# A macaron block on eight cores: rebuilding the opening of the first stage

### What does this kernel compute?

```python
def ffn(x, weight, aux_weight1, aux_weight2, bias):
    h = x @ weight @ aux_weight1 @ aux_weight2
    return tanh(h + bias)

def attn(x, Wq, bq, Wk, bk, Wv, bv, Wo, bo):
    Q, K = elu(x @ Wq + bq) + 1, elu(x @ Wk + bk) + 1
    value = x @ Wv + bv
    KV, Ksum = sum(K * value, axis=1), sum(K, axis=1)
    V = Q * KV[:, None, :] / (Q * Ksum[:, None, :] + 1e-6)
    return gelu(V @ Wo + bo)

x = x + 0.5 * ffn(layernorm(x), ...)
x = x + attn(layernorm(x), ...)
x = x + 0.5 * ffn(layernorm(x), ...)
```

### What does the change do?

PT is computed on all eight PSUM banks at once, first for the left halves of Wt's columns and then for the right, so A1 is loaded before each left half-chunk and the right halves follow. M's upper half is accumulated on eight banks as A2 arrives; its lower half is done in eight units, with the transposes of the first four normalised blocks between them. ScalarE and VectorE share the evictions. The bias rows BF and BO are loaded after the first tiles of x, and Wq two steps into the stage (j = 2) instead of before it (j = -1). On GpSimd the issue of Wk and Wv now stands ahead of the first reciprocal deviations. The first norm moves from VectorE to ScalarE, and the feed-forward runs five steps ahead instead of six. On ScalarE the second norm now stands ahead of tanh within a step.

```diff
+    BANK = [PP[i // 2][:, 512 * (i % 2): 512 * (i % 2) + 512] for i in range(6)] + [psT[i].bitcast(F32) for i in range(2)]
+
+
+    def mbank(u):
+        return BANK[u if u < 6 else u - 4]
...
-        s.dma_start(out=BF, in_=brow_d["bfn"].partition_broadcast(128)).then_inc(s_const, 16)
-        s.dma_start(out=BO, in_=brow_d["bo"].partition_broadcast(128)).then_inc(s_const, 16)
...
         load_x(0)
+        s.dma_start(out=BF, in_=brow_d["bfn"].partition_broadcast(128)).then_inc(s_bf, 16)
         s.wait_ge(s_a2[NCH - 1], 16)
         load_x(1)
         load_x(2)
+        s.dma_start(out=BO, in_=brow_d["bo"].partition_broadcast(128)).then_inc(s_bo, 16)
...
         for c in range(NCH):
-            load_chunk(W1, wt_d, c, s_w1[c])
             load_chunk(W2, a1_d, c, s_w1[c])
+            g.dma_start(out=W1[:, D * c: D * c + 512], in_=wt_d[128 * c: 128 * c + 128, 0:512]).then_inc(s_w1[c], 16)
+        for c in range(NCH):
+            g.dma_start(out=W1[:, D * c + 512: D * c + D],
+                        in_=wt_d[128 * c: 128 * c + 128, 512:1024]).then_inc(s_wh[c], 16)
         for c in range(NCH):
             load_chunk(W3, a2_d, c, s_a2[c])
...
+        def rstd_act(i, b, ready, freed, done):
+            m, r = mv[i][b % 4], rs[i][b % 4]
...
-        rstd_ln1(0)
-        rstd_ln1(1)
-        g.wait_ge(p_pt, 8)
+        g.wait_ge(p_pt, 16)
         load(W1, wk_d, s_wk)
         load(W2, wv_d, s_wv)
-        for j in range(-7, NB):
-            if 0 <= j + 9 < NB:
-                rstd_ln1(j + 9)
-            if 0 <= j + 6 < NB:
-                rstd_act(j + 6, v_s2, a_n2, g_r2)
-            if j == -1:
-                g.wait_ge(p_m, 8)
+        for b in range(4):
+            rstd_act(1, b, v_s1, a_n1, g_r1)
+        for j in range(-5, NB):
+            if 4 <= j + 8 < NB:
+                rstd_act(1, j + 8, v_s1, a_n1, g_r1)
+            if j + 5 < NB:
+                rstd_act(2, j + 5, v_s2, a_n2, g_r2)
+            if j == 2:
+                g.wait_ge(p_m, 16)
                 load(W3, wq_d, s_wq)
...
+        for h in range(2):
+            for c in range(NCH):
+                if h == 0:
+                    t.wait_ge(s_w1[c], 32)
+                else:
+                    t.wait_ge(s_wh[c], 16)
+                for m in range(NCH):
+                    if h == 1 and c == 0:
+                        t.wait_ge(a_pt if m % 2 == 0 else v_pt, m // 2 + 1)
+                    ins = t.matmul(out=BANK[m], lhsT=W2[:, D * c + 128 * m: D * c + 128 * m + 128],
                                    rhs=W1[:, D * c + 512 * h: D * c + 512 * h + 512],
                                    start=(c == 0), stop=(c == NCH - 1))
+                    if c == NCH - 1:
+                        ins.then_inc(p_pt, 1)
...
+        for c in range(NCH):
+            t.wait_ge(s_a2[c], 16)
+            for u in range(8):
+                if c == 0:
+                    t.wait_ge(a_pt if u % 2 == 0 else v_pt, 4 + u // 2 + 1)
+                ins = t.matmul(out=BANK[u], lhsT=pt_block(c, u // 2),
+                               rhs=W3[:, D * c + 512 * (u % 2): D * c + 512 * (u % 2) + 512],
+                               start=(c == 0), stop=(c == NCH - 1))
                 if c == NCH - 1:
-                    ins.then_inc(p_pt, 1)
-        for m in range(3, NCH):
-            t.wait_ge(a_pt, m - 2)
-            for h in range(2):
-                for c in range(NCH):
-                    ins = t.matmul(out=PP[m % 3][:, 512 * h: 512 * h + 512],
-                                   lhsT=W2[:, D * c + 128 * m: D * c + 128 * m + 128],
-                                   rhs=W1[:, D * c + 512 * h: D * c + 512 * h + 512],
-                                   start=(c == 0), stop=(c == NCH - 1))
-            ins.then_inc(p_pt, 1)
-        for m in range(NCH):
-            pair = PP[(NCH + m) % 3]
-            if m < 3:
-                t.wait_ge(a_pt, NCH + m - 2)
+                    ins.then_inc(p_m, 1)
...
+        def product_unit(u):
+            if u < 6:
+                t.wait_ge(a_m if u % 2 == 0 else v_m, u // 2 + 1)
             else:
-                t.wait_ge(a_m, m - 2)
-            for h in range(2):
-                for c in range(NCH):
-                    if m == 0 and h == 0:
-                        t.wait_ge(a_pt, c + 1)
-                        t.wait_ge(s_a2[c], 16)
-                    ins = t.matmul(out=pair[:, 512 * h: 512 * h + 512],
-                                   lhsT=Vb[c // 4][:, D * (c % 4) + 128 * m: D * (c % 4) + 128 * m + 128],
-                                   rhs=W3[:, D * c + 512 * h: D * c + 512 * h + 512],
-                                   start=(c == 0), stop=(c == NCH - 1))
+                t.wait_ge(a_m if u % 2 == 0 else v_m, 4 + u // 2 - 2 + 1)
...
+        for u in range(8):
+            product_unit(u)
+            if u % 2 == 1 and u >= 3:
+                u1_transpose(u // 2 - 1)
+        u1_transpose(3)
...
+        for j in range(-5, NB):
             k, q = j // 4, j % 4
             if j == 0:
                 t.wait_ge(s_wk, 16)
                 t.wait_ge(s_wv, 16)
-            if 0 <= j + 6 < NB:
-                ffn1(j + 6)
-            if 0 <= j + 7 < NB:
-                u1_transpose(j + 7)
+            if j + 5 < NB:
+                ffn1(j + 5)
+            if 4 <= j + 6 < NB:
+                u1_transpose(j + 6)
...
+        def norm1(b):
+            a.wait_ge(g_r1, b + 1)
+            if b >= 2:
+                a.wait_ge(p_t1, b - 1)
+            a.activation(out=U[b % 2], in_=XR[(b // 4) % 3][:, D * (b % 4): D * (b % 4) + D], func=AF.Identity,
+                         bias=rs[1][b % 4][:, 2:3], scale=rs[1][b % 4][:, 1:2]).then_inc(a_n1, 1)
...
+        norm1(0)
+        norm1(1)
+        for u in range(0, 8, 2):
+            m = 4 + u // 2
+            a.wait_ge(p_m, 2 * m + 1)
+            a.activation(out=Mb[:, D * m: D * m + 512], in_=mbank(u), func=AF.Copy).then_inc(a_m, 1)
+            if u in (2, 4):
+                u1_out(u // 2 - 1)
+                norm1(u // 2 + 1)
+        u1_out(2)
+        u1_out(3)
...
-        for j in range(-7, NB):
+        for j in range(-5, NB):
             k, q = j // 4, j % 4
-            if 0 <= j + 6 < NB:
-                tanh1(j + 6)
+            if 0 <= j + 4 < NB:
+                norm2(j + 4)
+            if 4 <= j + 7 < NB:
+                norm1(j + 7)
+            if 4 <= j + 6 < NB:
+                u1_out(j + 6)
+            if j + 5 < NB:
+                tanh1(j + 5)
             if j >= 0:
                 k_out(k, 2 * q)
-            if 0 <= j + 7 < NB:
-                u1_out(j + 7)
-            if 0 <= j + 5 < NB:
-                norm2(j + 5)
             if 0 <= j + 4 < NB:
                 u2_out(j + 4)
...
-        for j in range(-9, NB):
+        for h in range(2):
+            for m in range(1, NCH, 2):
+                v.wait_ge(p_pt, NCH * h + m + 1)
+                v.tensor_copy(out=Vb[m // 4][:, D * (m % 4) + 512 * h: D * (m % 4) + 512 * h + 512],
+                              in_=BANK[m]).then_inc(v_pt, 1)
+        for m in range(4):
+            v.wait_ge(p_m, 2 * m + 2)
+            v.tensor_copy(out=Mb[:, D * m + 512: D * m + D], in_=BANK[2 * m + 1]).then_inc(v_m, 1)
+        for b in range(4):
+            stats1(b)
+        for u in range(1, 8, 2):
+            m = 4 + u // 2
+            v.wait_ge(p_m, 2 * m + 2)
+            v.tensor_copy(out=Mb[:, D * m + 512: D * m + D], in_=mbank(u)).then_inc(v_m, 1)
+        v.wait_ge(s_bf, 16)
+
+        for j in range(-5, NB):
             k, q = j // 4, j % 4
-            if 0 <= j + 8 < NB:
-                norm1(j + 8)
-            if 0 <= j + 6 < NB:
-                bias1(j + 6)
-            if j + 9 < NB:
-                stats1(j + 9)
-            if 0 <= j + 6 < NB:
-                resid1(j + 6)
+            if j + 5 < NB:
+                bias1(j + 5)
+            if 4 <= j + 8 < NB:
+                stats1(j + 8)
+            if j + 5 < NB:
+                resid1(j + 5)
+                stats2(j + 5)
             if j >= 0:
                 k_feature(k, 2 * q)
                 kv_product(k, 2 * q)
-            if 0 <= j + 6 < NB:
-                stats2(j + 6)
```

More of the change, by code:

```diff
@@ L70, in build_program @@
     sem = nc.alloc_semaphore
-    s_const = sem("s_const")
+    s_const, s_bf, s_bo = sem("s_const"), sem("s_bf"), sem("s_bo")
     s_w1 = [sem(f"s_w1_{c}") for c in range(NCH)]
+    s_wh = [sem(f"s_wh_{c}") for c in range(NCH)]
     s_a2 = [sem(f"s_a2_{c}") for c in range(NCH)]
@@ L84, in build_program @@
     p_q, p_t3, p_o, p_f2 = (sem(n) for n in ("p_q", "p_t3", "p_o", "p_f2"))
-    a_pt, a_m, a_t1, a_th1, a_n2, a_t2, a_kr = (sem(n) for n in ("a_pt", "a_m", "a_t1", "a_th1", "a_n2", "a_t2", "a_kr"))
+    a_pt, a_m, a_n1, a_t1, a_th1, a_n2, a_t2, a_kr = (sem(n) for n in ("a_pt", "a_m", "a_n1", "a_t1", "a_th1", "a_n2", "a_t2", "a_kr"))
     a_q, a_ln, a_w, a_g, a_n3, a_th2 = (sem(n) for n in ("a_q", "a_ln", "a_w", "a_g", "a_n3", "a_th2"))
```

(115 more changed lines are left out.)

### Where does the old version spend its time?

The page is one execution under the profiler, slowest core; times in us unless marked ns, Lnnn a source line. Parts: engine busy times, 40 slices in busy tenths (PEclk is TensorE's granted clock), DMA queues, the critical chain, the costliest instruction groups (busy, mean ns, idle before and its releaser), DMA issues.

```text
span 1664.2 us, 25252 instructions; the slowest of 8 cores (1655.0 to 1664.2 us)
## 1 busy us (share of the span) xinstructions
PE 1508.5 (91%) x7936; PEld 718.8 (43%) x7936; DVE 1159.8 (70%) x1874; ACT 980.8 (59%) x1263; POOL 321.6 (19%) x544
## 2 busy tenths in 40 slices
PE   3948699999999999999998899998899999899986
PEld 1424354454455445444443344444444444444433
DVE  0146677777777777777446778778777877877776
ACT  0324455555565565555557777766777776677742
POOL 3023222222222222222000011111111111111110
PEclk9989899999999999999999999999999999999988
DMA  9845333333332333331273033322333332223212
GB/s 154 207 70 143 99 114 127 127 127 127 127 108 95 127 127 103 108 119 53 102 196 108 14 114 127 126 74 93 113 115 114 127 127 76 96 108 115 89 64 89
DMA packets 35490, 185.16 MB, mean 111 GB/s; under 512 B 3360, under 2 KB 3360, under 8 KB 27168
## 3 DMA queue, kind: packets, MB, share of 16 engines
q1 hardware_dynamic: 27744, 168.88, 28.9%
q0 software_dynamic: 7616, 14.68, 5.9%
HBM read 114.34 MB, written 83.89 MB: 119 GB/s over the span
## 4 chain that ended last, share of the span: by engine, by line
PE 65%; ACT 14%; issue 9%; DVE 7%; DMA 3%; DVEq 2%; POOL 1%; ACTq 0%; POOLq 0%; SPq 0%
PE pp L276 35%; PE pp L269 25%; PE psT L282 4%; ACT rr L509 4%; ACT er L501 3%; ACT rr L502 2%; DVE tr L678 2%; DMA W<-A 2%; ACT tr L538 2%; DVEq L567 1%; DVE tr L697 1%; ACT rr L515 1%; DVE vb L666 1%; ACT L538 1%; DMA xr<-x 1%
## 5 line engine op out<-in xcount | busy, mean ns | idle before, releaser
L276 PE MATMUL pp<-u2f,W 128*128 128x512 bf16 x3072 | 696.7, 381 | 12.1 <-DVE tr L678 8.2
L269 PE MATMUL pp<-Mb,uf 128*128 128x512 bf16 x2048 | 470.2, 384 | 47.5 <-ACT uf L441 42.0
L276 PEld LDWEIGHTS pp<-u2f,W 128*128 128x128 bf16 x3072 | 295.0, 98 | 341.6 <-issue 20.1
L269 PEld LDWEIGHTS pp<-Mb,uf 128*128 128x128 bf16 x2048 | 201.4, 99 | 295.6 <-issue 61.7
L449 ACT ACTIVATE tr<-tr 128x1024 f32<-128x1024 f32 x64 | 67.7, 1057 | 337.6 <-DVE tr L591 337.6
L269 PE MATMUL pp<-W,vb 128*128 128x512 bf16 x1024 | 246.1, 396 | 14.4 <-DVE tr L697 12.9
L201 POOL TENSOR_SCALAR rs<-mv 128x1 f32<-128x1 f32 x128 | 43.5, 340 | 799.6 <-DVE mv L568 799.6
L565 DVE BATCH_NORM_STATS2 bst<-xr 128x6 f32<-128x512 f32 x192 | 131.7, 686 | 57.1 <-DMA xr<-x 55.4
L269 PEld LDWEIGHTS pp<-W,vb 128*128 128x128 bf16 x1024 | 102.6, 102 | 146.3 <-issue 41.2
L282 PE MATMUL psT<-ibf,u 128*128 128x128 bf16 x1536 | 119.1, 222 | 44.9 <-DVE uf L673 44.9
L608 DVE SCALAR_TENSOR_TENSOR er<-er,rr 128x512 f32<-128x512 f32 x128 | 88.1, 689 | 80.7 <-ACT rr L474 80.5
(11 more groups left out here) (49 smaller groups left out, 1562.5 us busy)
## 6 DMA issues: line engine op xcount, KB each, us to landing
xr<-x SPq DMA_DIRECT2D x16, 2048.0 KB, 12.6
y1sp<-xr SPq DMA_DIRECT2D x16, 2048.0 KB, 6.4
xr<-y1sp SPq DMA_DIRECT2D x16, 2048.0 KB, 10.2
out<-xr SPq DMA_DIRECT2D x64, 512.0 KB, 2.6
u2sp<-u2f SPq DMA_DIRECT2D x16, 1024.0 KB, 5.7
u2f<-u2sp SPq DMA_DIRECT2D x16, 1024.0 KB, 12.2
W<-A POOLq DMA_DIRECT2D x16, 256.0 KB, 29.5
W<-Wt POOLq DMA_DIRECT2D x8, 256.0 KB, 17.7
```

The source lines that it names most:

```text
L269: ins = t.matmul(out=pair[:, 512 * h: 512 * h + 512], lhsT=lhs[:, lcols(c): lcols(c) + 128], rhs=rhs[:, D * c + 512 * h: D * c + 512 * h + ...
L276: ins = t.matmul(out=bank, lhsT=w[:, D * d + 128 * c: D * d + 128 * c + 128], rhs=fm[:, TILE * d: TILE * d + TILE], start=(d == 0), stop=( ...
```

### What were the times without the change?

| what | value |
|---|---|
| time, median of 3 runs | 1663.79 us |
| the profiled execution's own time | 1665.78 us |
| its span (slowest core) | 1664.2 us |
| TensorE (PE) busy | 1508.5 us, 91% |
| VectorE (DVE) busy | 1159.8 us, 70% |
| ScalarE (ACT) busy | 980.8 us, 59% |
| GpSimd (POOL) busy | 321.6 us, 19% |
| PE busy in the first 200 us | 129.2 us |
| PE busy from 200 to 780 us | 580.0 us |

### What was expected?

TensorE is busy from 200 to 860 us, so only that part's start can move; the opening is limited by GpSimd behind its own weight loads. Terms -6 + 10 + 3 - 4 = +3 us gave 1667 us, range 1650 to 1682.

### What happened to the run time?

Slower: a run takes 0.91% more time than it did.

| | before | after |
|---|---|---|
| time, median | 1663.51 us | 1680.61 us |
| ratio to before, 95% interval | | 1.0091, 1.0051 to 1.0131 |
| span of the profiled slowest core | 1664.2 us | 1680.0 us |
| mean granted TensorE clock, that core | 0.971 | 0.963 |

The change makes the kernel 17.1 us slower by the medians, 1.0%; the ratio puts it at 0.9%. The loss comes from the first 300 us: from 300 to 860 us TensorE is busy for all of the 560 us in both kernels, and in their last 664 us it is busy 598.34 and 597.00 us.

The account below looks back on a forecast made before the run.

Parts of the forecast that it names:

- both waits: Opening: TensorE stands 13.63 us behind the Wk and Wv loads and 12.94 us behind Wq; both stay.
- block 0 would stand behind the first one: Opening: block 0's deviation waits behind Wk and Wv, so work done before 101.69 comes after; about plus 10 us.
- Its split: Work moved behind the Wk and Wv wait: first feed-forward product 3.6 us, half of M's lower-half units 6.9 us.
- longer steps, less the shorter lead: Prologue: second norm ahead of tanh lengthens steps from about 7 to 9 us; shorter lead returns most; plus 3.
- the loads would land at 96: Opening: Wk and Wv, issued earlier, fill a 6 us gap in the DMA engines and land near 96; minus 6 us.
- its way to end slower: Half rows of Wt cost as much as whole: Wk, Wv some 13 us later; with Wq's wait fully exposed, 1684 us.
- 11 of the 15 us of the stop behind the query weights would remain: Wq at j = 2: two steps of about 11.3 us partly hide 12.94 plus 2.2 us slow restart; minus 4.
- the two terms that were to give time back: Opening: earlier landing of Wk and Wv, minus 6 us, and Wq partly hidden at j = 2, minus 4 us.

### Why the time rose, and where the prediction held

The kernel's opening waits for a drain on GpSimd. GpSimd issues the loads of the key and value weights, and the reciprocal deviations of the norms stand behind them in its program, with a drain between their instructions, which makes one wait for the other's result. In both kernels, both times that a deviation came while a weight load was outstanding, the instruction behind the first drain started only when that load had landed: at 101.69 us in the kernel before, with the value weights landed at 101.5 (issued at 66.15, landed 35.3 us later); at 102.12 in the changed one (46.87 + 53.7 = 100.6); and behind the query weights at 175.91 (150.71 + 25.0 = 175.7) and 220.01 (190.15 + 29.7 = 219.9). The distance from landing to instruction is the same on all eight cores, though the landings differ by up to 5.3 us: 0.23 us in the first case, 1.54 in the second, 0.19 in the other two. The 1.54 us belong to GpSimd's first deviation, whose second instruction seems to start late by itself: in the kernel before it came after 2.13 us of idle time with no weight load under way, that of the next deviation after 0.15. That it is the drain that holds GpSimd is read from the order: the instruction ahead of it ran at 65.29 us with both loads under way, the one behind it waited. A kernel without the drain was not tried.

**The main cause.** The change put the issue of the key and value weights ahead of the deviations of the first four blocks; before, two blocks were ahead. So the first norm, half of M's lower product with its evictions, and the first feed-forward product now come after 102 us. TensorE stood for 35.48 us in place of 13.63. With those four deviations put back ahead of the two loads, and nothing else altered, the changed kernel took 1658.0 us in place of 1680.6, and was 0.3% faster than the kernel before. The weights landed at about the same time (103.2 us) though they were issued 26 us later. So the other parts of the change together are no loss; this order is. (Before, two deviations stood ahead and here four, so the 22.6 us are more than the 17.1 that the change cost; a kernel with two ahead and the rest of the change was not tried.)

**The sum of the two traces.** The drain ends at 102.12 in place of 101.69: +0.4 us. The first feed-forward product behind it starts 15.5 us later in place of 4.9: +10.6. From there to the first key product it takes 42.1 us in place of 43.7, six blocks each: -1.6. One block less is then done, and its product and transpose cost TensorE 3.9 us: +3.9. The stop behind the query weights is 15.84 us and 2.4 of slow restart in place of 12.94 and 2.2: +3.1. Sum +16.4; the medians differ by 17.1, the spans by 15.8. The trace shows the same steps as they add up: the first key product comes 9.4 us later than before (159.64 against 150.25), the first sum over a sequence 12.7 (356.19 against 343.53), the fourth 16.8 (874.61 against 857.80).

Against this, the prediction point by point:

- It said that the change keeps both waits and that block 0 would stand behind the first one, for about 10 us. Right: 10.6 us. Its split was not: it gave 6.9 us to M's units, but with M finished ahead of the norms the kernel took 1677.3 us, only 3.4 less, since ScalarE's chain of norms and evictions of transposes sets that moment almost as late (10.2 us after the drain).
- It said that longer steps, less the shorter lead, add 3 us. The sum was about right (-1.6 and +3.9), the reason wrong: it took the second norm ahead of tanh to lengthen the steps. With tanh first again the kernel took 1694.9 us, 14.3 more. With a lead of five this order is the faster one.
- It said that the loads would land at 96, minus 6 us. This step failed: they landed at 100.6 on that core, and the drain ended at 102.12. The gap in the DMA engines was filled, but Wt in half rows takes more of their time: the weight queue was busy for 66.1% of the first 110 us against 62.8% before, for the same 10.49 MB, and a packet of 1024 B took 127 ns where one of 2048 B took 218. With whole rows again the weights landed at 95.4 on the mean of the eight cores in place of 98.2, the latest core left the drain at 98.6, and the kernel took 1676.6 us, 4.1 less. The prediction had this only as its way to end slower, at up to 13 us; it cost about 3. The Trainium skill's page "DMA: Bandwidth & Descriptors" (section Specifications) gives 512 B as the least transfer for the full rate; the half rows here, 2 KB read and 1 KB written, cost time all the same, and the measurement decides.
- It said that 11 of the 15 us of the stop behind the query weights would remain, minus 4 us. This step failed too: 18.2 remain. The load took 29.7 us to land, in place of 25.0: beside a load of x and a store, which the earlier place had as well, stood the 2 MB store of the first results, issued at 186.22 us and landed at 194.5. Two steps of 11.3 us hide no more of it than the earlier place did. With the old place restored the kernel took 1677.7 us, 2.9 less, which is within the uncertainty of the comparison.

So the two terms that were to give time back, 10 us together, gave none (+0.4 and +3.1), and the forecast of 1667 us became 1680.6. The way and the mechanism of the loss were as forecast; the two gains were mis-sized. A rise of 3 us was forecast and one of 17 came; that the time still lies in the range of 1650 to 1682, 1.4 us from its end, is owed to the width of the range.

What stays open: about 2 of the 6 us by which the drain ends later than 96 (half rows cover 2.8, GpSimd's first deviation 1.3), and a kernel with the lead of five alone, which was not tried.

### What carries over to other kernels?

On the engine that issues weight loads, look at what stands behind each of them in program order: here a drain there held the engine until the load had landed, up to 36.61 us, where the issue took 0.90. Put the small work that the next stage waits for ahead of the issue, even if the load goes out much later; 26 us later made the drain end only 1.3 us later here. The DMA engines, busy all the time from 50 to 90 us in the changed kernel, had set the landing, not the issue. Before preparing work early, check that nothing it needs is behind such a wait.

### What did the runs show that was not expected?

A GpSimd weight load is over for the issuing engine in 0.90 us and lands up to 53.7 us later; GpSimd met that landing only at the drain, and the profile shows that time as "issue". The Trainium skill's page "Perfetto Trace Analysis" (section DMA Instruction — SWDGE (GPSIMD)) says that such an instruction ends in the profile when its descriptors are written, not when data have moved; the trace agrees (0.90 against 53.7 us).

A stop taken away in one place can come back in part in another: with the query weights loaded at the end of the first stage, the stop of 15.84 us was gone, but TensorE waited 3.7 to 6.0 us at the change of stages for a load that it had not waited for before, and the kernel gained 11.9 us.

The order of a few short instructions on ScalarE, an engine busy for 63% of the span, was worth 14.3 us.
